# Row-maxima products on 32-row tiles, issued in pairs, in a two-layer decoder

## The diff under test

Both operands of a maxima product are cut to the 32 rows of the head. TensorE waits before every even head for the maxima of all the heads before it, and issues two heads one after the other into the two banks; VectorE waits before every even head for both products. In x1 one reduce takes both banks and writes two columns. On TensorE a pair of maxima products follows two score blocks, or both halves of the values.

```diff
-                            dve.wait_ge(sem("x_mp"), 32 * seen_pairs(l, i) + 16 * b + h + 1)
+                            if h % 2 == 0:
+                                dve.wait_ge(sem("x_mp"), 32 * seen_pairs(l, i) + 16 * b + h + 2)
...
                                                                        xa["msc0"][:, b, S + h:S + h + 1])
-                            else:
-                                at = 2 * XD * h + XD
-                                ins = nc.vector.tensor_reduce(xa["msc1"][:, b, at:at + 1], sc, AX.X, ALU.max)
-                            ins.then_inc(sem("x_mx"), 1)
+                                ins.then_inc(sem("x_mx"), 1)
+                            elif h % 2 == 0:
+                                two = xa["msc1"][:, b].rearrange("p (h d) -> p h d", h=XH)[:, h:h + 2, XD:XD + 1]
+                                nc.vector.tensor_reduce(two, PB[0:S, 0:2, 0:S2], AX.X, ALU.max).then_inc(sem("x_mx"), 2)
...
-                            if h >= 2:
-                                pe.wait_ge(sem("x_mx"), 32 * xi + 16 * b + h - 1)
-                            o = PB[0:S, h % 2, 0:NK]
-                            nc.tensor.matmul(o, xa["q1"][:, b, h // 4, h % 4], xa["k2"][:, b, h // 4, 0:NK], start=True, stop=True).then_inc(sem("x_mp"), 1)
+                            if h >= 2 and h % 2 == 0:
+                                pe.wait_ge(sem("x_mx"), 32 * xi + 16 * b + h)
+                            o, rr = PB[0:S, h % 2, 0:NK], slice(32 * (h % 4), 32 * (h % 4) + 32)
+                            nc.tensor.matmul(o, xa["q1"][rr, b, h // 4, h % 4], xa["k2"][rr, b, h // 4, 0:NK], start=True, stop=True).then_inc(sem("x_mp"), 1)
...
-                            def one_maximum():
+                            def two_maxima():
 
                                 for h in heads:
-                                    return maxima(*ahead, [h])
+                                    return maxima(*ahead, [h, next(heads)])
...
                                 for k in range(2):
                                     scores(i, b, u, k)
-                                    one_maximum()
+                                two_maxima()
...
                                     for half in range(2):
                                         values(i, b, u // 2 - 1, half)
-                                        one_maximum()
+                                    two_maxima()
```

## What the kernel has to compute

```python
# layer 0 (mask added); layer 1 is the same without a mask, with an output projection
q = _split_heads(query @ Wq.T + bq, B)          # B x 16 x 100 x 16
k = _split_heads(key @ Wk.T + bk, B)            # B x 16 x 361 x 16
v = _split_heads(value @ Wv.T + bv, B)
scores = jnp.einsum('bhqd,bhkd->bhqk', q, k) / math.sqrt(HEAD_DIM)
scores = jnp.where(mask[:, None, :, :] == 0, NEG_INF, scores)
attn = jax.nn.softmax(scores, axis=-1)
out = jnp.einsum('bhqk,bhkd->bhqd', attn, v)
x = _layernorm(x + out)
```

## Where the time went without the edit

| | |
|---|---|
| device time, median of 3 | 1073.35 us |
| span of the profiled execution | 1069.2 us |
| TensorE matmul busy | 903.6 us (85%) |
| VectorE busy | 690.4 us (65%) |
| ScalarE busy | 383.1 us (36%) |
| GpSimd busy | 384.1 us (36%) |
| maxima products (L1408), 256 | 97.6 us busy, 385 ns each, 27.2 us idle before them |
| maxima of x0 (L990), 128 | 67.6 us busy, 533 ns each, 30.9 us idle before them |
| maxima of x1 (L994), 128 | 66.0 us busy, 530 ns each, 8.5 us idle before them |

### One profiled run, no edit

The page is one execution under the profiler, slowest core; times in us unless marked ns, Lnnn a source line. Parts: engine busy times, 40 slices in busy tenths (PEclk is TensorE's granted clock), DMA queues, the critical chain, the costliest instruction groups (busy, mean ns, idle before and its releaser), DMA issues.

```text
span 1069.2 us, 18571 instructions
## 1 busy us (share of the span) xinstructions
PE 903.6 (85%) x6908; PEld 801.1 (75%) x6908; DVE 690.4 (65%) x1316; ACT 383.1 (36%) x613; POOL 384.1 (36%) x239
## 2 busy tenths in 40 slices
PE   3997489898996999997966999897898989868994
PEld 3887468787875999987964787677686868668994
DVE  3765667777772357576448875643787778527886
ACT  3432234444443637252411222222344445412331
POOL 2321323313132423324115766963334141323441
PEclk9977679998997899999988999998799999969998
DMA  6100101101003211110010000000000000021110
GB/s 207 35 0 1 42 12 30 37 7 42 0 1 139 84 41 39 39 69 29 0 30 1 1 1 0 0 1 30 1 31 30 2 0 0 1 59 30 44 44 31
DMA packets 6912, 31.87 MB, mean 30 GB/s; under 512 B 740, under 2 KB 740, under 8 KB 5736
## 3 DMA queue, kind: packets, MB, share of 16 engines
q1 hardware_dynamic: 6318, 28.48, 8.3%
q10 hardware_dynamic: 542, 2.68, 0.8%
HBM read 30.33 MB, written 0.82 MB: 29 GB/s over the span
## 4 chain that ended last, share of the span: by engine, by line
PE 64%; DVE 17%; issue 9%; ACT 6%; POOL 3%; DMA 1%; DVEq 1%; POOLq 0%; ACTq 0%
PE PB L1251 36%; PE PB L1408 5%; PE PB L1601 5%; PE PB L1582 3%; PE PB L1448 3%; ACT q L613 3%; PE PB L1431 3%; DVE kg L1135 2%; PE PB L1434 1%; PE PB L1433 1%; POOL q L385 1%; DVE xtok L1102 1%; PE PB L1437 1%; PE PB L1268 1%; DVE msc L994 1%
## 5 line engine op out<-in xcount | busy, mean ns | idle before, releaser
L385 POOL TENSOR_TENSOR q<-qs,q 32x400 fp32r<-32x400 f32 x64 | 71.2, 1112 | 239.6 <-ACT q L613 236.0
L1408 PE MATMUL PB<-k,q 128*100 128x362 f32 x256 | 97.6, 385 | 27.2 <-DVE msc L994 11.9
L621 ACT ACTIVATE xp<-PB 128x800 f32<-128x800 f32 (+1 forms) x96 | 80.3, 838 | 95.1 <-PE PB L1434 51.8
L990 DVE CUSTOM_DVE_ANT_0 masked<-PB,pen 100x361 f32<-100x361 f32 x128 | 67.6, 533 | 30.9 <-PE PB L1408 30.6
L1408 PEld LDWEIGHTS PB<-k,q 128*100 128x100 f32 x256 | 44.5, 175 | 55.5 <-DVE msc L994 20.3
L605 ACT ACTIVATE kt<-PB,lobk,cols 128x362 fp32r<-128x362 f32 x64 | 41.9, 655 | 88.1 <-PE PB L1251 88.1
L1251 PE MATMUL PB<-xH,slotH 128*128 128x256 f32 (+3 forms) x168 | 53.3, 317 | 23.3 <-DVE xL L831 13.8
L1251 PE MATMUL PB<-w2H,hH 128*100 128x256 f32 x256 | 71.8, 280 | 0.0
L1251 PE MATMUL PB<-w2H,hL 128*100 128x256 f32 x256 | 71.7, 280 | 0.0
L1251 PE MATMUL PB<-w2L,hH 128*100 128x256 f32 x256 | 71.7, 280 | 0.0
L994 DVE TENSOR_REDUCE msc<-PB 100x1 fp32r<-100x361 f32 x128 | 66.0, 530 | 8.5 <-PE PB L1408 6.5
(11 more groups left out here) (280 smaller groups left out, 2709.5 us busy)
## 6 DMA issues: line engine op xcount, KB each, us to landing
craw<-ctxT_dram SPq DMA_DIRECT2D x6, 768.0 KB, 4.3
f1raw<-wf_dram SPq DMA_DIRECT2D x12, 384.0 KB, 3.2
w1raw<-we_dram SPq DMA_DIRECT2D x4, 1024.0 KB, 4.9
w2raw<-we_dram SPq DMA_DIRECT2D x4, 1024.0 KB, 4.9
wraw<-ctxT_dram SPq DMA_DIRECT2D x2, 768.0 KB, 4.6
wraw<-wa_dram SPq DMA_DIRECT2D x2, 768.0 KB, 4.8
wraw<-wx_dram SPq DMA_DIRECT2D x2, 768.0 KB, 5.2
wraw<-wx_dram SPq DMA_DIRECT2D x2, 640.0 KB, 3.9
```

Of the source, the lines that this page charges most:

```text
L385: nc.gpsimd.tensor_tensor(xa["q2"][rr, b, :, j], xa["qs"][rr, :, S * b:S * b + S], xa["q1"][rr, b, :, j].bitcast(F32), ALU.subtract).then_ ...
L621: nc.scalar.activation(xa["p"][0:CHUNK[c], c, 8 * gp:8 * gp + 8].rearrange("p (a h) q -> p a (h q)", a=2), PB[0:CHUNK[c], bank:bank + 2, 0 ...
L990: ins = nc.vector.tensor_tensor_reduce(xa["masked"][:, h % 2], sc, xa["pen"][0:S, b, 0:S2].bitcast(F32), 1.0, -3e38, ALU.add, ALU.max, xa[ ...
L1408: nc.tensor.matmul(o, xa["q1"][:, b, h // 4, h % 4], xa["k2"][:, b, h // 4, 0:NK], start=True, stop=True).then_inc(sem("x_mp"), 1)
```

## Expected

TensorE set the pace in the first cross attention, VectorE in the second; pairs remove their overlap. Chains of 8 and 12 us plus 4 us per opening make 28, partly hidden, so 24 us: 1097 us, range 1080 to 1112.

## Measured

Run time went up by 3.2%.

The changed kernel takes 1107.87 us (median of 4 runs, 1094.07 to 1110.4) against 1073.40 us before: the ratio is 1.0315, 95% interval 1.0273 to 1.0357. Run again beside the last experiments it took 1096.12 us against 1069.36 us, ratio 1.0262 (1.0188 to 1.0336). The profiled execution has a span of 1108.6 us against 1069.2 us.

A forecast was written before the change was run, and what follows sets the result against it.

The forecast's parts named there:

- The pace of a pair: Two heads' maxima: from 1.44 to about 1.65 us in the first cross attention, from 1.05 to about 1.6 in the second.
- The openings: Opening sixteen maxima of each layer: 9.48 us in the second, nothing else on TensorE, becomes 13 us; 4 us in each.
- The time of the 32-row products: Maxima products on TensorE: the second 32-row product probably runs alongside the first, saving time that TensorE would then wait.
- The sum: Chains grow 8 us in the first layer and 12 in the second, openings 4 each: about 28, with hiding 24 us.
- The layer norm's sequences: Three of seven chains per layer, held by layer norm on VectorE, grow by perhaps 0.7 us.
- The other side: Second products free (about 0.16 us each, 128, some 20 us), VectorE keeps up, TensorE paces: about 1058 us; faster 0.08.

The follow-up runs named there:

- the last experiments: Changed kernel with one or two more score products per pair in the second cross attention, issued twice over the same result: 1105.85 and 1106.11 us.

## Looking back

### Why the prediction was right, and which of its steps missed

The main cause of the loss is that TensorE and VectorE now wait for each other once per pair: with two banks for one pair, both have to be full before VectorE begins and empty before TensorE issues, so they take turns where they used to overlap. With the waits per head put back (and with them one maximum per operation in the second cross attention), while the 32-row tiles and the order in pairs stayed, the kernel took 1074.84 us, ratio 1.0028 to the kernel before; the changed kernel took 1107.87 and, in a second set of runs, 1096.12 us, ratios 1.0315 and 1.0262. With the waits kept and only the operands put back to 128 rows it took 1105.82 us. In the profiled executions the first cross attention, from its first maxima product to its last maxima, took 183.4 us before, 198.0 us changed and 185.8 us with the waits per head; VectorE takes the maxima by the same operations in all three. The second took 173.4, 197.4 and 182.7 us. So the waits, in the second with the one reduce that goes with them, make most of the loss, 26.8 of 38.6 us. Of what is left, 9.3 us lie in the second, where the mean granted clock is 0.88 against 0.96 before; how they divide between the clock and the gaps around the 32-row products is not shown.

- **The pace of a pair.** Forecast: from 1.44 to 1.65 us in the first cross attention and from 1.05 to 1.6 us in the second. Measured: 1.68 and 1.51 us. The reduce over 722 elements, forecast at 0.91 us from a reduce of that size elsewhere, took 0.91. This step held, except that 1.05 us was the pace before only where VectorE ran without a break: over a whole sequence of the second layer a pair came every 1.21 us.
- **The openings.** Forecast: the sixteen maxima that run alone at the start of a layer become 4 us longer in each. Measured: 11.09 to 14.70 us and 10.04 to 13.34 us, so 3.6 and 3.3 us, and the waits per head take all of it back. This step held.
- **The time of the 32-row products.** Forecast: the second product runs alongside the first, and TensorE then waits with the time saved. The first half held: a pair of 32-row products is over in 0.41 us, of 128-row products in 0.57. The second half failed. Each change from 128-row to 32-row products leaves the weight load idle for 0.27 us, and each change back for 0.18 us. With only the tiles changed, one product after each score block, a head's step in the first cross attention went from 0.72 to 1.09 us and the kernel took 1126.32 us, ratio 1.0530. In pairs TensorE therefore needs 1.65 us by itself in that layer (so measured with the waits per head put back, where it issued without waiting for VectorE), about as much as the waits allow, and nothing is left over. The Trainium skill, TensorEngine Tiling (Array Packing), section Key Properties, says both: different tiles work in parallel, and "Changing tiling mode (not just tile) drains the TensorE". The trace agrees with both, by the 0.41 us and by the gaps of 0.27 and 0.18 us.
- **The sum.** Forecast: 8 us in the first layer's chains and 12 in the second's, with the openings 28, lessened to 24 us. Measured in the profiled execution: 14.6 us in the first layer and 24.0 in the second; in another one 16.8 and 17.0. The 2.5 us by which each chain of the second layer was to grow do not come out of the pace that was forecast with it (eight pairs at 0.55 us more are 4.4 us). And a term was missing, the granted clock. At the full clock (2.4 GHz) a sequence of the second cross attention without layer norm grew from 21.8 to 23.7 us, less than the forecast 2.5 us; but the mean granted clock of that layer fell from 0.96 to 0.85, as stretches ran at the lower level (1.2 GHz), and the same sequence takes 25.5 us at a mean of 0.92 and 26.8 us at 0.87. Two executions of the changed kernel differ by that: the same five sequences took 133.4 us in one and 128.6 us in the other, against 117.8 before.
- **The layer norm's sequences.** Forecast: 0.7 us more in each. In the profiled execution two of the three in the first cross attention became 0.5 to 0.8 us shorter (from 26.7 and 26.6 us, at a mean clock of 0.87, to 26.0 and 26.1 us, at 0.93): there the low stretch moved into the following sequence, 24.9 us at the full clock before and 28.5 us at 0.88 after. In the second the same two became 2.3 and 4.7 us longer in that execution and 1.5 and 1.8 us longer in another, at clocks of 0.78 to 0.89.
- **The other side.** Forecast: about 1058 us if the second products are free and VectorE keeps up (the 20 us named for it would give 1053). With the waits per head the time was 1074.84 us. VectorE did keep up in the first cross attention, but a pair took 1.65 us there against 1.44 before: the gaps use up what the pairs save.

So the direction, the mechanism and the pace were right, and the 1097 us forecast lies between the two sets of runs (1096.12 and 1107.87). The sum was too low: the two layers grew by 38.6 us in one profiled execution and by 33.7 in another, where 28 us were forecast and 4 of them were to hide. That 1097 comes so close to the 1096.12 us of the second set is luck, as its profiled execution reached the first maxima product 7.7 us earlier than that of the kernel before (128.15 against 135.89 us), in a part that was not changed. Not settled: how the loss divides between waiting and the lower clock. The waiting makes a loss without it: with pairs of 128-row products a sequence at the full clock took 27.1 us in the first layer, against 24.8 before, and 24.7 in the second, against 21.8. But one or two products more per pair, put into the waits of the second, did not bring the clock back for certain (1105.85 and 1106.11 us). Not settled either: what the one reduce over two heads gives alone, 0.91 us for two against 1.05, since it was not tried without the waits that it needs.

### What to carry to other kernels

Two buffers that are handed over one at a time let two engines overlap; handed over as a pair they are one buffer, and the engines take turns. Before fusing two operations of the consumer, set what the fused one saves against the overlap that it takes away: here the reduce saved 0.14 us per pair in the second layer (1.05 to 0.91), and the pair still came 0.46 us later (1.05 to 1.51). A second pair of buffers might keep both (not tried here). And count the gaps of 0.27 and 0.18 us on its two sides before cutting a product to fewer rows: one alone between full-height products cost 0.37 us more here than the full product did, and even two together, with the waits per head, took 1.65 us per pair in the first layer against 1.44; more than two in a row were not tried.

### What the runs showed of the hardware

- A 32-row product between 128-row products lengthened the step by 0.37 us (0.72 to 1.09); two of them on different rows and banks, back to back, were over in the 0.41 us of one, and the next weight load started 0.34 us after either.
- The granted clock of the changed kernel fell in stretches that the kernel before passed at the full level. The windows below, of 1 us each in the first cross attention of the changed kernel, show one (the first number after the length is TensorE's busy time, the third last the granted clock): it fell at about 228 us, after three microseconds in which TensorE had been busy for 0.73, 0.82 and 0.21 us, waiting for the last maxima, and the projections behind it ran at half the clock until some way into the window at 234 us. Around the end of the same sequence the kernel before was busy for 0.69, 0.48 and 0.41 us in three consecutive microseconds, less in sum, and stayed at the full level; so these figures do not tell by themselves why the clock fell in one and not in the other.

```profile
225.00:226.00 1.00, 0.73 (x32) 0.51 (x24) 0.87 (x3) 0.44 (x1) 0.00 (x0) 1.00 0.00 0
226.00:227.00 1.00, 0.82 (x18) 0.49 (x18) 0.32 (x3) 0.00 (x0) 0.00 (x0) 1.00 0.00 0
...
227.00:228.00 1.00, 0.21 (x5) 0.14 (x1) 1.00 (x5) 0.00 (x0) 0.00 (x0) 0.98 0.06 16
228.00:229.00 1.00, 1.00 (x17) 0.62 (x17) 0.96 (x2) 0.00 (x0) 0.00 (x0) 0.50 0.00 0
...
234.00:235.00 1.00, 1.00 (x7) 1.00 (x7) 0.00 (x0) 0.00 (x0) 0.00 (x0) 0.61 0.00 0
```

- Two executions of the changed kernel reached the first maxima product at 128.15 and at 136.11 us, with a granted clock of 0.87 and 0.81 up to there: 8 of the 16.1 us between their spans (1092.5 and 1108.6) lie ahead of everything that was changed.
